# Narrower waits between two attention layers, the last batch's residual moved forward, one projection moved a tick

## What was changed

The common wait behind the ticks goes, on ACT, DVE, POOL and PE; the DMA queue (SP) keeps it. POOL waits instead for the last softmax transposes of layer 1, ACT for the last normalised output, and PE, before the second head's scores of group 0, for the last split of `x1`. DVE has no wait of its own. The last batch's residual moves from tick 72 to tick 71, ahead of `q2T_low(0)`; its transpose and split move from ticks 75 and 76 to tick 71, between the work on the query and on the new key. Of projection 0, parts 0 and 1 move from tick 64 to tick 65: part 0 behind that tick's softmax transpose, part 1 behind the transpose of the inverse sums.

```diff
--- before.py
+++ after.py
@@ -718,7 +718,7 @@
                     rope_q(0)
                     rope_k(0)
                     newton(0)
-            phase1_done(e)
+            e.wait_ge(ev("pe_t1"), STEPS)
             cached_kT_low(0)
             split_v(0)
             for i in range(GROUPS):
@@ -985,7 +985,7 @@
                 if s == 0:
                     if 0 <= b - 1 < B:
                         inverse1(b - 1)
-                    if 0 <= b - 2 < B:
+                    if 0 <= b - 2 < B - 1:
                         residual1(b - 2)
                 if s == 1:
                     if b + 1 < B:
@@ -994,7 +994,7 @@
                         lora_weight_high(b + 3)
                 if s == 2 and 0 <= b - 1 < B:
                     o1_norm(b - 1)
-                if s == 4 and 0 <= b - 2 < B:
+                if s == 4 and 0 <= b - 2 < B - 1:
                     x1T_low(b - 2)
                 if s == 7:
                     if b + 2 < B:
@@ -1010,11 +1010,12 @@
                     new_v_low(0)
                     rope_k(0)
                 if n == STEPS + 7:
+                    residual1(B - 1)
                     q2T_low(0)
                     scale_k(0)
+                    x1T_low(B - 1)
                     new_kT_low(0)
 
-            phase1_done(e)
             for i in range(GROUPS):
                 nxt, prev = i + 1 < GROUPS, i > 0
                 max2(i, 0)
@@ -1284,9 +1285,10 @@
                 if n == STEPS + 7:
                     cached_kT_high(0)
                     q2T_high(0)
+                    x1T_high(B - 1)
                     new_kT_high(0)
 
-            phase1_done(e)
+            e.wait_ge(ev("dv_on"), B)
             v_high(0)
             for i in range(GROUPS):
                 nxt, prev = i + 1 < GROUPS, i > 0
@@ -1502,6 +1504,8 @@
                     e.wait_ge(ev("dv_qt"), i + 1)
                     e.wait_ge(ev("po_kt"), i + 1)
                 if h == 1:
+                    if i == 0:
+                        e.wait_ge(ev("dv_x1T"), B)
                     since(e, "dv_acc", i - 1)
                     since(e, "dv_pt", KC * i)
                 if h >= 2:
@@ -1630,9 +1634,13 @@
                         q1T(b + 1)
                     if b + 2 < B:
                         cond(b + 2, 1)
+                if n == STEPS + 1:
+                    proj(0, 0)
                 if s == 1 and 0 <= b - 1 < B:
                     inv1T(b - 1)
-                if s == 3 and 0 <= b - 2 < B:
+                if n == STEPS + 1:
+                    proj(0, 1)
+                if s == 3 and 0 <= b - 2 < B - 1:
                     x1T(b - 2)
                 if s == 2:
                     if 0 <= b - 1 < B:
@@ -1655,16 +1663,13 @@
                     cond(b + 3, 0)
                 if n in FACTORS_AT:
                     lora_factor(FACTORS_AT.index(n))
-                if n == STEPS:
-                    proj(0, 0)
-                    proj(0, 1)
                 if n == STEPS + 3:
                     proj(0, 2)
                 if n == STEPS + 7:
                     q2T(0)
+                    x1T(B - 1)
                     new_kT(0)
 
-            phase1_done(e)
             for i in range(GROUPS):
                 nxt, prev = i + 1 < GROUPS, i > 0
                 scores2(i, 0)
```

## The computation

```python
x = x + attn1(cond(x, lora_weight[ids]))              # layer 1: 32 heads of 16, 8 kv heads, causal
# layer 2: paged attention, 32 heads of 128, 8 kv heads, 512 cached keys + 128 new ones
q, k, v = x @ Wq.T, x @ Wk.T, x @ Wv.T
q, k = rope(rmsnorm(q)), rope(rmsnorm(k))
probs = softmax(mask(q @ concat(k_cache[pages], k).T * SCALE))
o = (probs @ concat(v_cache[pages], v)) @ Wo.T
x = x + o @ ffn_kernel + bias + lora(o)
```

## Baseline

| | us |
|---|---|
| median of 3 runs | 1378.95 (1378.76 to 1378.96) |
| profiled execution | 1379.19 |
| its span | 1377.4 |
| TensorE (PE) busy | 1310.7 (95%) |
| PE weight load (PEld) busy | 1127.4 (82%) |
| VectorE (DVE) busy | 905.7 (66%) |
| ScalarE (ACT) busy | 885.2 (64%) |
| GpSimd (POOL) busy | 927.6 (67%) |

### Profiler output for the unedited kernel

The page is one execution under the profiler, slowest core; times in us unless marked ns, Lnnn a source line. Parts: engine busy times, 40 slices in busy tenths (PEclk is TensorE's granted clock), DMA queues, the critical chain, the costliest instruction groups (busy, mean ns, idle before and its releaser), DMA issues.

```text
span 1377.4 us, 28808 instructions
## 1 busy us (share of the span) xinstructions
PE 1310.7 (95%) x7824; PEld 1127.4 (82%) x7824; DVE 905.7 (66%) x2414; ACT 885.2 (64%) x2686; POOL 927.6 (67%) x1083
## 2 busy tenths in 40 slices
PE   5688977899999999999999999999999999999998
PEld 4466755788888888888888888888888888888876
DVE  6576765566666666666666666666666666677642
ACT  3567786566666666666666666666666666666631
POOL 5457634677777767876777777777777777768710
PEclk8899999899999999999999999999999999999999
DMA  5867672443234323442344234324422442232213
GB/s 192 230 186 214 168 205 66 115 130 101 62 95 131 103 67 91 137 110 63 89 135 101 63 107 136 83 63 128 132 67 64 127 130 68 70 65 62 48 39 99
DMA packets 244481, 149.51 MB, mean 109 GB/s; under 512 B 159962, under 2 KB 206426, under 8 KB 243298
## 3 DMA queue, kind: packets, MB, share of 16 engines
q1 hardware_dynamic: 239714, 130.90, 36.4%
q0 software_dynamic: 4608, 16.78, 3.7%
HBM read 118.22 MB, written 29.36 MB: 107 GB/s over the span
## 4 chain that ended last, share of the span: by engine, by line
PE 83%; POOL 1%; ACT 1%; DMA 1%; issue 1%; DVE 1%; SPq 0%; ACTq 0%; DVEq 0%; POOLq 0%
PE bank L1527 7%; PE pair L1515 6%; PE pair L1516 6%; PE pair L1517 6%; PE bank L1540 5%; PE bank L1542 5%; PE bank L1541 5%; PE pair L1335 4%; PE bank L1472 4%; PE pair L1336 4%; PE pair L1337 4%; PE bank L1473 4%; PE bank L1474 4%; PE pair L1527 3%; PE bank L1336 2%; PE bank L1337 2%
## 5 line engine op out<-in xcount | busy, mean ns | idle before, releaser
L678 POOL TENSOR_TENSOR prob<-prob,stats 128x640 f32<-128x640 f32 x256 | 315.7, 1253 | 77.2 <-DVE stats L918 76.9
L1202 ACT ACTIVATE prob<-prob,stats 128x640 f32<-128x640 f32 x256 | 213.0, 832 | 90.0 <-DVE stats L909 86.7
L909 DVE CUSTOM_DVE_ANT_0 prob<-pair,key_mask,stats 128x640 f32<-128x640 f32 x256 | 226.3, 884 | 59.7 <-PE pair L1517 54.6
L667 POOL TENSOR_TENSOR V_l<-kv,V_h 128x512 fp32r<-128x512 f32 x64 | 82.8, 1293 | 135.4 <-ACT V_h L1190 135.4
L1515 PE MATMUL pair<-KT_h,QT_h 128*128 128x320 f32 x512 | 165.4, 323 | 2.9 <-POOL KT_l L673 2.9
L923 DVE TENSOR_TENSOR PT_l<-bank,PT_h 128x512 fp32r<-128x512 f32 x214 | 144.8, 685 | 28.8 <-ACT PT_h L1209 28.8
L1516 PE MATMUL pair<-KT_l,QT_h 128*128 128x320 f32 x512 | 159.5, 312 | 0.0
L1517 PE MATMUL pair<-KT_h,QT_l 128*128 128x320 f32 x512 | 159.5, 311 | 0.0
L1209 ACT ACTIVATE PT_h<-bank 128x512 fp32r<-128x512 f32 x214 | 127.5, 599 | 42.4 <-PE bank L1527 42.4
L875 DVE TENSOR_TENSOR qk<-bank,tabs 128x512 f32<-128x512 f32 x64 | 44.2, 691 | 125.7 <-ACT sq_junk L1151 125.7
L1527 PE MATMUL bank<-ident,prob 128*128 128x128 f32 x856 | 124.9, 272 | 0.0
(11 more groups left out here) (218 smaller groups left out, 3810.0 us busy)
## 6 DMA issues: line engine op xcount, KB each, us to landing
tabs<-tabs_dram SPq DMA_DIRECT2D x64, 256.0 KB, 3.7
kv<-rows_dram SPq DMA_DIRECT2D x64, 256.0 KB, 4.7
kv<-in_v_cache SPq DMA_DIRECT2D x1024, 16.0 KB
rows_dram<-rows_in SPq DMA_DIRECT2D x28, 512.0 KB, 3.4
wst<-in_w_qkv SPq DMA_DIRECT2D x32, 384.0 KB, 4.3
wost<-in_w_o SPq DMA_DIRECT2D x32, 256.0 KB, 3.2
lw_raw<-in_lora_w SPq DMA_DIRECT2D x7, 1024.0 KB, 7.0
qst<-qk_dram SPq DMA_DIRECT2D x48, 128.0 KB, 4.3
```

The costliest lines, as they stand in the source:

```text
L678: e.tensor_tensor(prob[:, h, :], prob[:, h, :], inv2[:, h:h + 1].broadcast_to([P, KEYS]), ALU.mult)\
L909: e.tensor_tensor_reduce(out=prob[:, h, :].rearrange("p (a k) -> p a k", a=2), in0=pair[h % 2][:, :, 0:KEYS // 2], in1=key_mask[:, b, :].r ...
L1202: e.activation(prob[:, h, :], prob[:, h, :], ACT.Exp, bias=nm2[:, h:h + 1], scale=-1.0, accum_out=sum2[:, h:h + 1]).then_inc(ev("ac_exp2"), 1)
```

## Timing with the edit

New time over old: 0.9947, so faster.

| | before | after |
|---|---|---|
| median of 8 runs each | 1379.51 us | 1373.89 us (1371.7 to 1374.59) |
| ratio, 95% interval | | 0.9947 (0.9936 to 0.9958) |
| span of the profiled execution | 1377.4 us | 1372.7 us |

A forecast was written before the change was run, and what follows sets the result against it. The prediction took a serial chain over all engines, not TensorE, to bound the kernel where the change acts. It summed 5.0 + 0.7 + 2.2 = 7.9 us, giving 1371.1 us, range 1368.3 to 1373.9; near 1373.2 if the clock still drops.

The forecast's parts named there:

- the serial chain at the layer boundary: At the layer boundary a serial chain over all engines, not TensorE, is the limit; scores begin near 239.3, 5.7 us earlier.
- the second term: TensorE's granted clock, 0.50 from 242 to 250 us, should stay up with idle time filled: 2.2 us more.
- Moving the projection: The last softmax transpose goes first, the value product no longer waits for its eviction, and the chain behind gains about 0.7 us.
- Taking the chain off POOL's path: POOL's cached-key split could end at 239.9, after its Newton steps, and scores begin near 240.05: 5.0 us earlier.
- The scores were to give back 2.2 us: The 24 score matmuls, about 6.4 us at the lower clock, take about 4.2 at full clock, held by DVE's four maxima.
- The forecast's last step: The chain to group 1's query follows the scores and keeps the gain, POOL's four normalisations just fitting.
- The feared slower ends: TensorE's clock drops elsewhere, or the earlier cache load holds the first groups back, by over 5.7 us: about 1382 us; slower 0.02.

## Review

### Why the prediction was right

The kernel became 0.53% faster (0.9947, interval 0.9936 to 0.9958); the forecast was 7.9 us less, at 1371.1, and the median came to 1373.89, within the range of 1368.3 to 1373.9 but at its edge. That it fell on this side of the edge is luck: four of the eight executions lie above 1373.9. Measured where the change acts, from the transposes of layer 1's softmax step 62 (ahead of all that was moved) to the first score matmul of layer 2's group 2, the gain is 6.95 us (54.28 to 47.33). All distances below are counted from these transposes.

**The main cause is the serial chain at the layer boundary, and it held.** Before, POOL could split the first group's cached keys only when the last batch's residual had been computed, transposed and evicted, all behind the first group's query work, and when its store had landed; the last half of the eviction ended last, at 243.56 us, the store had landed at 243.08. With that chain taken apart the first score matmul comes 14.19 us behind the transposes, against 19.25: 5.06 us earlier. Neither half of the edit gives all of it. The narrowed waits alone brought the first score to 16.81, because TensorE runs in program order and met the last residual's transposes first. The residual's move alone brought it to 15.96, because POOL still waited for the last half of the eviction and for the landing of the last store (both some 14.3 us behind the transposes), with its Newton steps done at 12.82. Both together, without the projection's move, brought it to 14.59. Over the stretch the waits alone won 2.71 us, the move alone 4.43, both 6.57, each with the clock as it fell in that trace; the timed runs put the two halves alike (0.9977 and 0.9981).

**The granted clock was the second term, and it was right.** In the kernel before the clock fell to 0.50, 1.2 GHz, at 240.93 us and stayed there for 10.2 us, over the last residual's transposes and nearly all of the first group's scores. The forecast put the fall behind the little work from 242 to 246 us (1.15 of 4 us busy), but it came before that, within the second of two waits of TensorE, 1.71 and 1.29 us, with one transpose between them (timeline, then the window: busy time and count of PE, PEld, DVE, ACT, POOL; PEclk, DMA share, GB/s):

```profile
239.50 0.30 PE L1497 MATMUL bank<-ident,qk 128*128 128x128 f32 x1 [1.71 <-DVE qk L890]
...
241.09 1.11 PE L1342 MATMUL pair<-ident,x 128*128 128x128 f32 x4 [1.29 <-DVE x L855]
```

```profile
238.00:242.00 4.00, 1.21 (x5) 0.85 (x5) 1.78 (x4) 0.71 (x2) 0.47 (x3) 0.87 0.02 7
```

After, the last residual's transposes stand in the first of these waits and the scores follow the new key's transpose at once. The waits left are 0.35 and 1.48 us, and the clock stays at 1.00, 2.4 GHz. The kernel before with nothing but 46 dummy transposes in these waits kept the clock too: the 24 score matmuls took 4.22 us and not 6.35, and the stretch fell by 2.47 us. The Trainium skill (TensorE: Matmul & The Clock Gate, section "HAM oscillation — how this bites in real kernels") describes a kernel whose matmul stream has idle gaps, there waits for a DMA, behind each of which the clock is back at its half rate. These traces agree in kind, with waits of 1.71 and 1.29 us for DVE; how much idle time it takes, no run here shows.

**Three sizes were each too large by some 0.3 us, and make up nearly all of the missing 0.95 us (7.9 forecast, 6.95 measured).**
- Moving the projection was put at 0.7 us and gave 0.40 at the first score (14.59 to 14.19), 0.38 over the stretch. Layer 1's last output matmuls came 0.41 us earlier (8.53 to 8.12 us). The value product's wait of 0.35 us for its transposed softmax went, and it came 4.19 us behind the transposes and not 4.62; the rest of the 0.7 was never there, since the same 12 matmuls of the projection stand ahead of it in either order.
- Taking the chain off POOL's path was put at 5.0 us and gave 4.66 (19.25 to 14.59). In the changed kernel the score matmuls started 0.42 us behind the end of POOL's split (243.52 to 243.94), where the forecast had 0.15. They stood behind the transpose of the new key, whose scaling on DVE took 1.06 us where the trace before had 0.28: it now ran beside POOL's split. With the scaling put ahead of the query's low part it took 0.29, the first score started on POOL's release, 0.15 us behind the split, and the stretch was 46.69, 0.64 less.
- The scores were to give back 2.2 us (6.4 to 4.2) and gave 1.93 (6.35 to 4.42), since their second half waited for that same new key: its first matmul started 0.50 us behind the one before, where the others in a row are 0.14 to 0.15 apart. With the scaling put first that wait was gone and the 24 took 3.98.

The forecast's last step, that the chain to group 1's query keeps the gain, held: POOL's sum of the two rotation products came 24.22 us behind the transposes and not 31.20, 6.98 earlier.

**The rest of the distance in the time lies outside the boundary.** Executions of one kernel differ by up to 7 us here: 29 of the kernel before ran from 1377.32 to 1384.36. The two profiled ones are 3.94 us apart, the changed one later, before they reach the first moved instruction, and 1.6 us apart the other way in the tail behind the last group's scores, where the clock was 0.57 for 4 us in the trace before and 1.00 after. So 6.95 at the boundary shows as 4.7 between the spans. Whether the tail belongs to the change stays open: of the eight kernels traced, the four whose clock fell at the boundary have this fall in the tail too, and the four others don't. One trace of each can't tell a link from chance.

The feared slower ends did not come. The loads for the second group began 14.7 us behind the transposes instead of 18.0, neither TensorE nor ACT waited for a DMA in group 0 or 1, and the clock fell at no new place behind the boundary.

### What to carry to other kernels

At the seam between two stages look for one wait that stands for many, and for the last piece of the old stage queued behind the first of the new: here each alone won a part (2.71 and 4.43 us over the stretch) and both 6.57, since the narrowed wait still leaves the late piece ahead in TensorE's program, and the moved piece is still waited for. A gap of some microseconds on TensorE costs twice, once as idle time and once as slow matmuls behind it; price both, and the second with its chance, since the stretch at the lower clock lasted from 0 to 10.2 us here. When executions scatter by more than the gain, measure in the trace from an event that the change can't have moved.

### What the runs showed of the hardware

An elementwise operation of DVE whose two inputs lie in SBUF (the key's scaling, 128x128) took 1.04 to 1.06 us in the three kernels where it began while POOL's 128x512 subtraction ran, and ended 0.14 us behind it in the changed kernel (243.66 and 243.52); in the five where it did not overlap that subtraction it took 0.28 or 0.29. Where DVE began first it lost nothing and POOL did: with the scaling moved, DVE's took 0.29 us, and POOL's 128x4 scaling, begun 0.06 us behind it, 0.33 instead of 0.23. DVE's subtraction of a PSUM and an SBUF operand took its usual 0.68 or 0.69 us beside the same POOL operation. The Trainium skill (GPSIMD Engine Reference, section "Specifications") states that GpSimd and VectorE share SBUF interfaces and contend when a DVE instruction has two SBUF inputs; the traces agree, with 0.77 us more for the scaling (1.06 against 0.29).

The fall of the clock is not the same from trace to trace for nearly the same idle time: it began 15.1 us behind the transposes of tick 62 and lasted 10.2 us in the kernel before, and began at 16.4 and lasted 6.8 with the projection's move alone. This is worth 0.6 us in the scores alone (6.35 against 5.74), and makes a single trace a poor judge of changes of that size at such a place. Whether the clock also falls at the boundary in some executions of the changed kernel can't be read from the record. It stayed at 1.00 there in the three traces of it, of the one without the projection's move and of the one with the scaling moved, and the mean clock of its eight executions was 0.987 to 0.990, against 0.981 to 0.988 in 29 of the kernel before; the means don't say where a fall lay.
